# Work spread over the projection, and inverse row sums widened by DMA instead of by TensorE

**Trace summary.** How to read it: one execution, slowest core, us unless ns; L and a number is a source line. 1 busy time by engine, 2 the same in 40 slices (tenths; PEclk the granted TensorE clock), 3 DMA queues, 4 the chain that set the end, 5 groups by cost and what they waited for, 6 DMA issues and landing times. The chain is left out here.

```text
span 3043.1 us, 53147 instructions
## 1 busy us (share of the span) xinstructions
PE 2884.8 (95%) x17052; PEld 2636.2 (87%) x17052; DVE 2167.4 (71%) x2655; ACT 1734.3 (57%) x2705; POOL 1570.7 (52%) x1154
## 2 busy tenths in 40 slices
PE   7996988999999999999999999999999999996999
PEld 6775978999999999989999999999999989985877
DVE  4552235888878788888887888878788888883344
ACT  2332234667666667666666766666666666663321
POOL 0002232657575657666665757574657676643230
PEclk9997999999999999999999999999999999997999
DMA  1115641112120202121111112120202121003621
GB/s 60 30 30 194 239 178 54 40 42 49 42 62 21 61 21 61 34 59 40 42 40 42 40 47 50 36 62 21 61 21 61 34 59 40 21 13 120 215 74 49
DMA packets 279031, 187.72 MB, mean 62 GB/s; under 512 B 217484, under 2 KB 248700, under 8 KB 277644
## 3 DMA queue, kind: packets, MB, share of 16 engines
q1 hardware_dynamic: 263808, 148.90, 17.7%
q10 hardware_dynamic: 14172, 32.51, 2.9%
q0 software_dynamic: 816, 3.19, 0.3%
HBM read 130.57 MB, written 50.86 MB: 60 GB/s over the span
## 5 line engine op out<-in xcount | busy, mean ns | idle before, releaser
L893 POOL TENSOR_TENSOR ca_keysum<-ca_keysum,ca_weights 128x448 f32<-128x448 f32 (+1 forms) x704 | 1119.8, 1591 | 59.7
L1070 DVE TENSOR_TENSOR ca_weights_lo<-ca_weights,ca_weights_hi 128x896 fp32r<-128x896 f32 x384 | 583.6, 1530 | 55.6 <-ACT ca_weights_hi L950 55.1
L932 ACT ACTIVATE ca_weights<-ca_bank 128x448 f32<-128x448 f32 (+1 forms) x832 | 443.2, 541 | 252.9 <-PE ca_bank L88 238.9
L1038 DVE TENSOR_TENSOR ca_keymax<-ca_bank,ca_keymax 128x448 f32<-128x448 f32 (+1 forms) x704 | 437.3, 621 | 71.7 <-ACT ca_weights L932 48.6
L1049 DVE TENSOR_TENSOR ca_weights<-ca_weights,ca_max_wide 128x1792 f32<-128x1792 f32 (+1 forms) x256 | 419.1, 1658 | 77.7 <-PE ca_max_wide L1217 77.7
L86 PE MATMUL ca_bank<-split_w_hi,split_ctx_hi 128*128 128x256 f32 x1536 | 443.1, 288 | 4.7 <-DVE ca_keymax L1038 3.2
L88 PE MATMUL ca_bank<-split_w_hi,split_ctx_lo 128*128 128x256 f32 x1536 | 431.1, 281 | 0.0
L87 PE MATMUL ca_bank<-split_w_lo,split_ctx_hi 128*128 128x256 f32 x1536 | 430.1, 280 | 0.0
L950 ACT ACTIVATE ca_weights_hi<-ca_weights 128x896 fp32r<-128x896 f32 x384 | 364.6, 949 | 103.8 <-PE ca_out L88 78.7
L890 POOL TENSOR_TENSOR ca_keysum<-ca_weights 128x448 f32<-128x448 f32 x64 | 74.2, 1160 | 617.3 <-ACT ca_weights L938 617.3
L86 PE MATMUL ca_bank<-split_ctx_hi,split_w_hi 128*128 128x384 f32 (+1 forms) x1024 | 356.0, 348 | 9.6 <-DMA ca_ident<-ident 9.6
(11 more groups left out here) (180 smaller groups left out, 5577.0 us busy)
## 6 DMA issues: line engine op xcount, KB each, us to landing
split_ctx_raw<-ctx SPq DMA_DIRECT2D x45, 768.0 KB, 5.7
q<-qp_q_stage_hi ACTq DMA_DIRECT2D x32, 448.0 KB, 2.5
q<-qp_q_stage_lo ACTq DMA_DIRECT2D x32, 448.0 KB, 2.6
ca_q_hi<-q SPq DMA_DIRECT2D x64, 224.0 KB, 3.4
ca_q_lo<-q SPq DMA_DIRECT2D x64, 224.0 KB, 3.7
oT<-ca_out_stage SPq DMA_DIRECT2D x64, 224.0 KB, 2.8
oe_o_raw<-oT SPq DMA_DIRECT2D x32, 448.0 KB, 3.6
split_ctx_raw<-ctx SPq DMA_DIRECT2D x15, 696.0 KB, 4.6
```

The lines of the kernel that those rows point to most:

```text
L893: nc.gpsimd.tensor_tensor(su[0:w], su[0:w], pr[0:w, c], ALU.add).then_inc(sum_ok, 1)
L932: nc.scalar.activation(pr[0:w, c], bank[0:w, c % NBANK, 0:NQ], ACT.Copy).then_inc(s_out, 1)
L1038: nc.vector.tensor_tensor(mx[0:w], bank[0:w, c % NBANK, 0:NQ], pr[0:w, 0] if c == 1 else mx[0:w], ALU.max).then_inc(max_ok, 1)
L1070: nc.vector.tensor_tensor(ptl[:, s], pr[:, c:c + 2], pth[:, s].bitcast(F32), ALU.subtract).then_inc(lo_ok, 1)
```

**Timings so far.**

| what | value |
|---|---|
| time, median of 3 | 3040.76 us |
| the profiled execution | 3044.85 us, span 3043.1 us |
| TensorE matmuls busy | 2884.8 us (95%) |
| VectorE, ScalarE, GpSimd busy | 2167.4, 1734.3, 1570.7 us |
| TensorE busy, 600 to 1600 us | 977.76 us at a granted clock of 0.99 |
| TensorE busy, 435 to 445 us (end of the projection) | 4.62 us at a granted clock of 0.55 |
| TensorE in the projection waits for low weights, 415 to 520 us | 1.6 us, once |
| VectorE idle before the keys' low part after the division (1043.60 and 1046.54 us) | 0.65 and 0.37 us |
| starts of neighbouring matmuls of 384 columns, 1032.96 to 1036.63 us | 0.17 to 0.18 us apart |
| DMAs of 224 KB, issue to landing | oT 2.8 us, q_hi 3.4 us, q_lo 3.7 us |

**Computes.**

```python
hidden_states = jnp.concatenate([context, latents], axis=1)
q = (latents @ Wq).reshape(b, q_len, N_KV_HEADS, N_GROUPS, HEAD_DIM)
k = (hidden_states @ Wk).reshape(b, kv_len, N_KV_HEADS, HEAD_DIM)
v = (hidden_states @ Wv).reshape(b, kv_len, N_KV_HEADS, HEAD_DIM)
scores = jnp.einsum('bqhgd,bkhd->bhgqk', q, k) * scale
attn = jax.nn.softmax(scores.astype(jnp.float32), axis=-1).astype(q.dtype)
out = jnp.einsum('bhgqk,bkhd->bqhgd', attn, v)
out = out.reshape(b, q_len, N_HEADS * HEAD_DIM)
return out @ Wo
```

**Patch.** Three things change. In the projection the last 12 heads (6 rounds of two) are unrolled, and the rounding of tail tokens, of weights and of context and the tail values are placed one piece behind each head, where they stood in blocks between pairs of heads. In cross-attention the first two context groups are loaded from period j = 1 on (before: j = 0), and the rounding of all four groups and GpSimd's low parts stand later in the order. The inverse row sums are no longer widened on TensorE: they are stored to DRAM (448 numbers) and loaded back to all 128 partitions by a second DMA; so that they lie in natural order, `turn_sum` turns every fourth column. ScalarE's copy of the output goes, and the division reads the accumulator itself. The diff, cut to its core:

```diff
+        LOOP = NP - 6
...
+            with pool.Fori(0, LOOP) as i:
+                for k in range(2):
+                    low_head(i, k)
+            for n in range(2 * (NP - LOOP)):
+                low_head(LOOP + n // 2, n % 2)
+                if n in (6, 7, 8, 9):
+                    low_ctx(2 * (n - 6))
+                    low_ctx(2 * (n - 6) + 1)
...
-            with act.Fori(0, NP - 3) as i:
-                two_heads(i, True)
...
-            two_heads(NP - 3, True)
...
+            with act.Fori(0, LOOP) as i:
+                for k in range(2):
+                    head(i, k, True)
+            for n in range(2 * (NP - LOOP)):
+                head(LOOP + n // 2, n % 2, LOOP + n // 2 < NP - 1)
+                if n < 2:
+                    tail_tokens(n)
+                elif n < 4:
+                    next_w(n - 2)
+                elif n < 8:
+                    next_ctx(n - 4)
+                elif n < 8 + TAIL_GROUPS:
+                    tail_values(n - 8)
...
+            with dve.Fori(0, LOOP) as i:
+                for k in range(2):
+                    low_queries(i, k)
+            for n in range(2 * (NP - LOOP)):
+                low_queries(LOOP + n // 2, n % 2)
+                if n in (3, 4):
+                    low_w(n - 3)
+                if n in (8, 9, 10):
+                    low_tail(n - 8)
+                if n in (7, 8, 9, 10):
+                    low_ctx(2 * DC + 2 * (n - 7))
+                    low_ctx(2 * DC + 2 * (n - 7) + 1)
...
-            with pe.Fori(0, NP - 1) as i:
-                two_heads(i)
-            pe.wait_ge(tails_ok, 2)
-            pe.wait_ge(next_w_lo, 2)
-            for g in range(TAIL_GROUPS):
...
+            def tail_values(g):
+                if g == 0:
+                    pe.wait_ge(tails_ok, 2)
+                    pe.wait_ge(next_w_lo, 2)
...
-            two_heads(NP - 1)
+
+            pe.wait_ge(x_lo, DC)
+            with pe.Fori(0, LOOP) as i:
+                for k in range(2):
+                    head(i, k)
+            for n in range(2 * (NP - LOOP)):
+                head(LOOP + n // 2, n % 2)
+                if n in (7, 8, 9):
+                    tail_values(n - 7)
...
+        def every_fourth(tile, q):
+            return tile[:].rearrange("p (t q) -> p q t", q=4)[:, q]
...
+            def widen_inverse(unit, j):
+
+                k = (j - 1) % 2
+                need(sp, rinv_ok, unit, NJ, j)
+                sp.nop().then_inc(issue, 1)
+                sp.dma_start(inv_dram[k].rearrange("(p q) -> p q", p=PAIR), rinv[:]).then_inc(inv_out, 16)
+                need(sp, inv_out, unit, 16 * NJ, 16 * j)
+                sp.nop().then_inc(issue, 1)
+                need(sp, o_ok, unit, NJ, j - 1)
+                sp.nop().then_inc(issue, 1)
+                sp.dma_start(iwide[:], inv_dram[k:k + 1].broadcast_to([P, NQ])).then_inc(inv_in, 16)
...
-                    if j == 0 and not last:
+                    if j == 1 and not last:
                         for g in (0, 1):
                             need(sp, c_lo, unit, CX, 0)
                             sp.nop().then_inc(issue, 1)
                             load(seq + 1, g)
                     if not (first and j == 0):
+                        widen_inverse(unit, j)
...
                 for j in range(NJ):
+                    if j == NJ - 1 and not last:
+                        low_ctx(unit, 3)
                     for part in range(NPART):
-                        if j == 2 and not last and part < 2:
-                            low_ctx(unit, part)
                         sums(unit, j, part)
+                        if j == 2 and not last and part == 1:
+                            low_ctx(unit, 0)
+                            low_ctx(unit, 1)
                     if j == 2 and not last:
                         low_ctx(unit, 2)
-                        low_ctx(unit, 3)
 
...
 
-            def out_raw(unit, j):
-
-                need(act, pv_ok, unit, CHUNKS, j * NCH)
-                need(act, o_ok, unit, NJ, j - 1)
-                nc.scalar.activation(oraw[:], acc[:, (j - 1) % 2, 0:NQ], ACT.Copy).then_inc(acc_out, 1)
...
-                    if j == NJ - 1 and ctx_next and c in (8, NCH - 1):
-                        high_ctx(unit, 2 if c == 8 else 3)
+                    if j == NJ - 1 and ctx_next and c == NCH - 1:
+                        high_ctx(unit, 2)
                 if j % 2 == 0:
                     for n in range(NV):
                         if after:
                             high_kv(unit, j, n)
-                        if n == 0 and before:
-                            out_raw(unit, j)
                         if n == 1:
-                            if j == 2 and ctx_next:
-                                high_ctx(unit, 0)
                             exponentials(unit, j, 0)
                             high_weights(unit, j, 0)
                         if n == 2:
                             exponentials(unit, j, 1)
                             high_weights(unit, j, 1)
-                            if j == 2 and ctx_next:
-                                high_ctx(unit, 1)
                         if n == 3:
                             exponentials(unit, j, 2)
                             exponentials(unit, j, 3)
+                            if j == 2 and ctx_next:
+                                high_ctx(unit, 0)
                         if n == 4:
                             high_weights(unit, j, 2)
+                        if n == 5 and j == 2 and ctx_next:
+                            high_ctx(unit, 1)
                 else:
                     for n in range(NK):
                         if after:
                             high_kv(unit, j, n)
...
 
-                need(dve, sb_ps, unit, NJ, j)
-                need(dve, acc_out, unit, NJ, j)
+                need(dve, inv_in, unit, 16 * NJ, 16 * j)
+                need(dve, pv_ok, unit, CHUNKS, j * NCH)
                 need(dve, o_out[(j - 1) % 2], unit, 16 * NJ // 2, 16 * ((j - 1) // 2))
-                nc.vector.tensor_tensor(ost[:, (j - 1) % 2], acc[:, j % 2, 0:NQ], oraw[:], ALU.mult).then_inc(o_ok, 1)
+                k = (j - 1) % 2
...
                 need(pe, sum_ok, unit, NJ * NMAX, j * NMAX)
-                need(pe, acc_out, unit, NJ, j - 1)
+                need(pe, o_ok, unit, NJ, j - 1)
                 for q in range(4):
-                    last = nc.tensor.transpose(acc[0:PAIR, j % 2, q * P:(q + 1) * P], su[:, q * PAIR:(q + 1) * PAIR], idn[:])
+                    last = nc.tensor.transpose(acc[0:PAIR, j % 2, q * P:(q + 1) * P], every_fourth(su, q), idn[:])
                 last.then_inc(st_ps, 1)
-
-            def wide_sum(unit, j):
-                need(pe, rinv_ok, unit, NJ, j)
-                widen(acc[:, j % 2], rinv, sb_ps)
...
                             turn_sum(unit, j)
-                    if n == 3 and before:
```

More of the change, by code:

```diff
@@ L585, in _, with low_head, low_ctx @@
             pool.nop().then_inc(q_ps, 2)
[L586 to L591, removed]
+            def low_head(i, k):
+                pool.wait_ge(w_hi, i * 2 + k + 1)
+                pool.wait_ge(q_ps, i * 2 + k + 1)
+                nc.gpsimd.tensor_tensor(wl[:, k], wr[:, k], wh[:, k].bitcast(F32), ALU.subtract).then_inc(w_lo, 1)
+            def low_ctx(n):
                 g, c = n // DC, n % DC
@@ L604, in _ @@
                 nc.scalar.activation(wh[:, k], wr[:, k], ACT.Copy).then_inc(w_hi, 1)
[L606 to L623, removed]
-            with act.Fori(0, NP - 3) as i:
-                two_heads(i, True)
-            act.wait_ge(x_lo, DC)
-            for k, x in enumerate((xh, xl)):
+            def head(i, k, more):
+                act.wait_ge(q_ps, i * 2 + k + 3)
+                act.wait_ge(stored[k], i * 32 + 32)
+                nc.scalar.activation(sh[:, k].rearrange("p (h t) -> p h t", h=2), qb[:, 2 * k:2 * k + 2, 0:HALF],
+                                     ACT.Copy, scale=SCALE2).then_inc(q_hi, 1)
+                if more:
+                    act.wait_ge(w_in[k], i * 16 + 32)
+                    nc.scalar.activation(wh[:, k], wr[:, k], ACT.Copy).then_inc(w_hi, 1)
+                act.wait_ge(q_hi, i * 2 + k + 1)
+                act.dma_start(q_dram[0, :, i * 2 + k], sh[:, k].bitcast(F32)).then_inc(stored[k], 16)
+                act.wait_ge(q_lo, i * 2 + k + 3)
+                act.dma_start(q_dram[1, :, i * 2 + k], sl[:, k].bitcast(F32)).then_inc(stored[k], 16)
@@ L629, in _, with tail_tokens @@
+            def tail_tokens(k):
+                if k == 0:
+                    act.wait_ge(x_lo, DC)
                 nc.scalar.activation(tails[k].rearrange("p c (b t) -> p c b t", t=TAIL),
-                                     x[:].bitcast(F32).rearrange("p c (b t) -> p c b t", t=T)[:, :, :, T - TAIL:T],
+                                     (xh, xl)[k][:].bitcast(F32).rearrange("p c (b t) -> p c b t", t=T)[:, :, :, T - TAIL:T],
```

(79 more changed lines are left out.)

**Outcome.** Slower: a run takes 0.86% more time than it did.

The changed kernel took 3067.47 us, the median of 5 runs (3066.57 to 3074.88); the kernel before took 3040.76 us (3038.91 to 3051.44, 5 runs). The ratio is 1.0086, with a 95% interval of 1.0065 to 1.0106. The profiled execution has a span of 3064.8 us, 21.7 us more than before.

What follows compares the result with a forecast made beforehand. The prediction took TensorE in attention to bound the kernel and summed 3040.8 - 26 (widening) - 12 (projection) + 5 (last head) = 3008 us, 8 times in 10 between 2990 and 3026 us.

Steps and rivals of the forecast that it cites:

- TensorE bounds the kernel where the change acts: Attention, 600 to 1600 us: TensorE is busy 977.8 of 1000 us at a granted clock of 0.99, so it binds.
- The turns cost 0.41 us per head, 26 us in all: Attention: widening the inverse sums by four turns on TensorE costs 0.41 us per head; removing it from 64 heads saves 26 us.
- Spreading the work of the projection gives 12 us back: Projection: spreading removes 10 us of TensorE waits for low tail and low weights, and some 2 us lost to the clock.
- The round trip of two DMAs takes 5 to 7 us and reaches nobody: Attention: inverse's store and wide load take 5 to 7 us per head, no steady stall; only the last head pays about 5 us.
- The reordered rounding is worth nothing: Attention: the reordered rounding of the context was priced at zero.
- Everything else stays, so the time is 3008 us: Whole kernel: the sum 3040.8 - 26 - 12 + 5 = 3008 us, with no other term.
- The strongest way to the other side: Attention: round trip queues behind context loads, takes 10.5 us; 64 us lost against 33 gained, 3072 us; slower had chance 0.06.

**Why the prediction was wrong.**

**The main cause.** The change moved the first instruction of TensorE's loop over the sequences to within 16 instructions of the end of a block in which code is fetched. Each of the 13 jumps back then waits for two blocks in turn, some 4.3 us (3.3 to 4.6) instead of at most 0.9 us, and TensorE comes out of the wait at a granted clock of 0.52 for another 5.5 us. The stretch with a jump, from one reduction of maxima to the next, takes 39.4 instead of 35.0 us. Over all stretches that lead into a sequence's first period (j = 0) this is 58.3 us more, while every other part of the kernel got shorter. With 16 empty instructions (each only increments an unused semaphore) ahead of the loop, and nothing else changed, the kernel took 3003.2 us where the kernel before took 3037.1 us beside it (one execution of each), and with 48 it took 3010.3 us (ratio to before 0.9892, interval 0.987 to 0.9914). With 256, a whole block, the stop stayed (3103.1 us). In the kernel before, 205 empty instructions brought the stop about and took it to 3148.0 us, of which 27 us are the instructions themselves.

The fetches show it as well. At a jump of the changed kernel two blocks are fetched, at 1029.8 and 1033.5 us, and the first matmul comes 2.8 us after the second; with 48 empty instructions they are fetched at 1028.1 and 1032.0 us, and the first matmul comes 2.8 us after the first. From 4 us before the jump to 8 us behind it the changed kernel, and then the one with 48 empty instructions, fetch:

```profile
q8 instruction: 3, 0.05, 1.8%
```

```profile
q8 instruction: 2, 0.03, 1.1%
```

Over a whole pass of the loop the changed kernel (1020 to 1166.2 us) fetches 10, and with 48 empty instructions (1015 to 1155.8 us) 9:

```profile
q8 instruction: 10, 0.16, 0.5%
```

```profile
q8 instruction: 9, 0.15, 0.5%
```

One block more per pass, 13 passes, makes the 161 packets of the change out of 148.

The Trainium skill, "Runtime: NRT & Kernel Launch", section "Instruction fetch mechanics", says that instructions are fetched in blocks of 16 KiB, 256 instructions, ahead in sequence, and that a taken branch whose target isn't at hand forces a fetch before execution goes on. The trace agrees: 2.64 MB in 161 packets are 16.4 KB each, and the only matmuls of the periods with an idle time of 4 us and no releaser stand right behind the jump.

That a start close to the block's end costs a second fetch is shown by the two stops, 0.86 us and after three matmuls 3.97 us, in the kernel before with 205 empty instructions.

**Point by point.**

- *TensorE bounds the kernel where the change acts.* Right: it was busy 978 of 1000 us in attention before.
- *The turns cost 0.41 us per head, 26 us in all.* Right in size, over in number. With the turns put back and the loop at the same place, stretches are 0.4 to 0.5 us longer in three of four; in the stretch into j = 3 the turns cost nothing, because TensorE waits 1.4 us there, by way of the maxima, for the sums on GpSimd. 18 us of the 26 were there.
- *Spreading the work of the projection gives 12 us back.* Right in kind and too small: the attention's first reduction comes 17.9 us earlier (496.8 to 478.9 us).
- *The round trip of two DMAs takes 5 to 7 us and reaches nobody.* Right: 5.45 us from the reciprocal to the division, against 5.2 us before, and VectorE waits for it 6.7 us in all, of which 5.2 us are the last head.
- *The reordered rounding is worth nothing.* Nearly, but not because nothing happened. With the turns in place the stretches into j = 3 sum to 601.7 us against 607.0 us before; the kernel before with 205 empty instructions and the old order has 603.8 us there, so only 2.1 of these 5.3 us are clearly the reordering's. It also brought a wait that wasn't there: ScalarE now waits for GpSimd's sums (30.6 us from 600 to 1600 us, 1.9 us before), and TensorE behind it, 22 us in 16 waits where it had 1.4 us in one. This wait is the one that swallows the gain of the turns in that stretch; the widening by DMA with the old order of the rounding wasn't run.
- *Everything else stays, so the time is 3008 us.* This step failed. The sum priced work and waits and put the cost of the loop's jump at no change, without a reason: it left out where the code stands. A jump cost 1.1 us before and 6.0 us in the change, 64 us in 13 jumps. The projection with 12 heads unrolled adds 490 TensorE instructions ahead of the attention, and the missing turns take 24 out; nothing was read of what a jump costs. It was in the trace of before: TensorE's waits (500 to 2900 us) had 10.0 us of "issue" in 13 pieces, the number of jumps, and the queue of instructions its 146 packets.
- *The strongest way to the other side was a round trip of 10.5 us, 1 us per head, 3072 us.* The number is close to the measured one by luck; the mechanism didn't occur. The loss is not spread over 64 heads, it stands at 13 places.

Without the stop the sum was good: 3003.2 us with 16 empty instructions, which cost 1.1 us themselves, against 3008 us forecast. In part this is luck too, because its terms err both ways: 6 us more came from the projection than forecast and 8 us less from the turns, and up to 5 us came in the stretches into j = 3, where nothing was forecast.

**What to carry to other kernels.**

When a change alters the number of instructions ahead of or in a long loop, look at the wait behind the jump back before believing any account by work: a wait of "issue" whose count is the number of jumps, and the packets of the instruction queue, tell it in two lines. Divide the time into periods by an instruction that comes once in each, and compare the periods by kind; a loss that sits in one kind only isn't a cost of the work that all kinds share. Before judging such a change, move the loop by a few empty instructions in both kernels, so that layout is not what is measured.

**What the runs showed of the hardware.**

- A jump back whose target stands within 16 instructions of the end of a 16.4 KB block cost TensorE some 4.3 us of idle time (3.3 to 4.6 in the changed kernel), elsewhere 0.3 to 1.3 us. At the 13 jumps of the change the first matmul came 2.2 to 2.8 us after the start of the second fetch, and with 48 empty instructions ahead of the loop 2.6 to 3.4 us after the start of the first.
- Although the loop is run again and again, its code is fetched anew in each pass: the loop of 1,845 instructions of the kernel before took 9 packets of 16.4 KB in one pass (1030 to 1171.5 us), and the one of 1,813 instructions in the change 10.
- An idle time of 4.3 us was followed by 5.7 us at a granted clock of 0.52; idle times of 0.42 and 0.68 us at the same place left it at 1.00.
- An empty instruction that increments a semaphore is not free on TensorE: 48 delayed the attention by 8.4 us, 208 by 29.3 us and 256 by 36.7 us, 0.14 to 0.18 us each. 16 delayed it by only 1.1 us, 0.07 us each, beside a wait of 8 us for a DMA; the 240 from 16 to 256 added 35.6 us, 0.15 us each.
